# Round 0's finished blocks go back to the sorted buffer, are gathered as token tiles and stored by batches

**Trace summary.** The page is one execution under the profiler, slowest core; times in us unless marked ns, Lnnn a source line. Parts: engine busy times, 40 slices in busy tenths (PEclk is TensorE's granted clock), DMA queues, the critical chain, the costliest instruction groups (busy, mean ns, idle before and its releaser), DMA issues. The chain is left out here.

```text
span 220.1 us, 2694 instructions
## 1 busy us (share of the span) xinstructions
PE 179.7 (82%) x876; PEld 138.9 (63%) x876; DVE 120.5 (55%) x342; ACT 73.1 (33%) x158; POOL 80.8 (37%) x77
## 2 busy tenths in 40 slices
PE   8989899998949999589998895588399960499950
PEld 8958477891626758344876784477288850388830
DVE  2597999944885438403367968987318340013330
ACT  2265255429152322200332130222457400845200
POOL 0144070600804473400001203275004777766772
PEclk9999999996985999967999999998569996559995
DMA  6997970008999000000000000022921326922231
GB/s 211 338 366 204 314 307 6 0 3 205 183 152 188 0 3 1 0 0 0 3 0 0 0 0 0 3 98 97 291 72 51 112 107 175 390 86 98 102 112 48
DMA packets 23309, 23.80 MB, mean 108 GB/s; under 512 B 5088, under 2 KB 20960, under 8 KB 23040
## 3 DMA queue, kind: packets, MB, share of 16 engines
q1 hardware_dynamic: 21088, 17.57, 29.9%
q0 software_dynamic: 2208, 6.07, 7.6%
HBM read 13.57 MB, written 10.06 MB: 107 GB/s over the span
## 5 line engine op out<-in xcount | busy, mean ns | idle before, releaser
L1108 PE MATMUL bank<-ew_raw,m 128*128 x120 | 32.8, 404 | 0.0
L1108 PEld LDWEIGHTS bank<-ew_raw,m 128*128 128x128 f32 x120 | 22.5, 207 | 2.5
L337 POOL TENSOR_TENSOR vprod<-cc 128x512 f32<-128x512 f32 x4 | 7.0, 1738 | 45.6 <-DVE cc L640 45.6
L1089 PE MATMUL bank<-small,x_f 128*128 128x128 f32 x60 | 11.6, 324 | 14.7 <-ACT x_f L505 12.1
L363 POOL DMA_INDIRECT out_dram<-early x15 | 14.4, 960 | 19.0 <-DVE early L833 15.4
L833 DVE SCALAR_TENSOR_TENSOR v_sb<-bank,v_sb 128x256 f32<-128x256 f32 x15 | 6.6, 479 | 25.6 <-PE bank L1108 25.5
L350 POOL DMA_INDIRECT sorted_x<-x_rows,index x16 | 15.6, 973 | 11.3 <-DVE x_rows L787 6.7
L1089 PEld LDWEIGHTS bank<-small,x_f 128*128 128x128 f32 x60 | 8.4, 165 | 17.5 <-issue 16.1
L363 POOL DMA_INDIRECT out_dram<-v_sb x15 | 14.4, 960 | 6.1 <-DVE v_sb L833 3.3
L327 POOL TENSOR_TENSOR prod<-m 128x512 f32<-128x512 f32 x4 | 6.8, 1698 | 26.5 <-DVE m L640 26.5
L1039 PE MATMUL bank<-ctx_sb,inv 128*128 128x256 f32 x64 | 14.8, 384 | 0.0
(11 more groups left out here) (164 smaller groups left out, 371.3 us busy)
## 6 DMA issues: line engine op xcount, KB each, us to landing
sorted_x<-zero SPq DMA_DIRECT2D x4, 960.0 KB, 11.0
ctx_sb<-ctx_dram SPq DMA_DIRECT2D x4, 512.0 KB, 6.2
x_rows<-x_dram SPq DMA_DIRECT2D x4, 512.0 KB, 8.5
ew_raw<-ew_dram SPq DMA_DIRECT2D x1, 2048.0 KB, 13.6
early<-sorted_x SPq DMA_DIRECT2D x3, 520.0 KB, 4.7
v_sb<-sorted_x SPq DMA_DIRECT2D x3, 520.0 KB, 5.7
inv<-inv_table_dram SPq DMA_DIRECT2D x1, 1024.0 KB, 9.7
w_raw<-wqk_dram SPq DMA_DIRECT2D x1, 512.0 KB, 7.1
```

The costliest lines, as they stand in the source:

```text
L1089: mm = nc.tensor.transpose(block_ps[:, (n % 2 * C + c) * P:(n % 2 * C + c + 1) * P], normed[:, k % SLOTS, (n % 2 * C + c) * P:(n % 2 * C + ...
L1108: mm = matmul(ps, halves[k % SLOTS][:, (n % 2 * C + c) * P:(n % 2 * C + c + 1) * P], w, start=False, stop=(c == C - 1))
```

**Old kernel.**

| what | value |
| --- | --- |
| median of 3 runs | 222.53 us (222.52 to 223.81) |
| profiled execution, its time | 221.87 us |
| profiled execution, its span | 220.1 us |
| mean granted clock of TensorE | 0.894 |
| busy: PE / PEld / DVE / ACT / POOL | 179.7 / 138.9 / 120.5 / 73.1 / 80.8 us |

**Task.**

```python
x = x + tanh(g_xattn) * autocorrelation(layernorm(x), ctx, ctx)   # FFTs over the tokens, top 6 delays
h = layernorm(x)
probs = softmax(h @ router_w.T + router_b)
weights, top1 = max(probs), argmax(probs)
y = h @ expert_w[top1].T + expert_b[top1]
out = x + tanh(g_ffn) * y * weights
```

**Patch.** SP stores each group of round 0's finished blocks back into `sorted_x[0]`. POOL, after the scatter of round 1, waits for all four of these stores and gathers the eight token tiles by eight indirect DMAs into `x_rows`; SP then stores the two batches to `out` by two plain DMAs. The fifteen scatters of round 0's blocks to `out` are gone. Besides, calls stand in another order on every engine: on POOL the scatter of round 1 comes straight after that of round 0, on PE the ranks of round 1 before the first block, on DVE the probabilities and slots of round 1 before the first `blocks_final`; in the attention part several products, spectra and the router of round 0 move.

```diff
@@ -71,7 +71,7 @@
     block_done=PAIRS, norm_ok=BLOCKS, final_ok=BLOCKS,
     cspec_ok=1, corr_done=1, top_ok=1, topi_ok=1, lasti_ok=1, wmax_ok=1, exp_ok=1, below_ok=1, keep_ok=1,
     wr_ok=1, w_ok=1, wt_done=1, wt_ok=1, whalf_ok=1, wc_ok=3, wf_done=1, wfhi_ok=1, wflo_ok=1)
-ONCE = """table_in small_in rest_in wqk_in wvo_in inv_in cnt_in pick_in ew_in gate_ok cleared token_ok tables_in scattered0 scattered1 out_done tables_ok whi_ok wlo_ok pick_ok
+ONCE = """table_in small_in rest_in wqk_in wvo_in inv_in cnt_in pick_in ew_in gate_ok cleared token_ok tables_in scattered0 scattered1 returned gathered stored out_done tables_ok whi_ok wlo_ok pick_ok
     ebhi_ok eblo_ok ebpart_ok eb_ok zero_ok dc_ok bo_ok mean_done rw_ok""".split()
 
 
@@ -308,7 +308,14 @@
                 sp.wait_ge(s[f"scattered{r}"], 16 * TILES)
                 for g, (a, b) in enumerate(GROUPS):
                     sp.dma_start(xs[r][g], sorted_x[r][a * P:b * P].rearrange("(n p) w -> p n w", p=P)).then_inc(xs_in[r][g], 16)
-            sp.wait_ge(s["out_done"], 16 * 2 * BLOCKS)
+            for g, (a, b) in enumerate(GROUPS):
+                wait(sp, "final_ok", 0, b)
+                sp.dma_start(sorted_x[0][a * P:b * P].rearrange("(n p) w -> p n w", p=P), xs[0][g]).then_inc(s["returned"], 16)
+            sp.wait_ge(s["gathered"], 16 * TILES)
+            for b in range(2):
+                sp.dma_start(out[b * L:(b + 1) * L].rearrange("(s p) d -> p s d", p=P), x_sb[:, b]).then_inc(s["stored"], 16)
+            sp.wait_ge(s["stored"], 16 * 2)
+            sp.wait_ge(s["out_done"], 16 * BLOCKS)
 
         @block.gpsimd
         def _(pool):
@@ -363,29 +370,36 @@
                     pool.indirect_dma_start(out, bass.IndirectOffsetOnAxis(rows[:, TOKEN:].bitcast(U32), 0),
                                             rows[:, 0:D], None).then_inc(s["out_done"], 16)
 
+            def gather_tokens():
+
+                pool.wait_ge(s["scattered0"], 16 * TILES)
+                pool.wait_ge(s["returned"], 16 * len(GROUPS))
+                for t in range(TILES):
+                    pool.indirect_dma_start(x_rows[:, t // S, t % S], None, sorted_x[0],
+                                            bass.IndirectOffsetOnAxis(index[:, 0, t:t + 1], 0)).then_inc(s["gathered"], 16)
+
             pool.memset(zero[:, :], 0.0).then_inc(s["zero_ok"], 1)
             weights_low(0)
             weights_low(1)
             correlate(0)
             correlate(1)
+            correlate(2)
+            convolve(0)
+            correlate(3)
+            convolve(1)
             add_bias(0)
             add_bias(1)
-            correlate(2)
+            convolve(2)
             add_bias(2)
-            convolve(0)
             add_bias(3)
-            convolve(1)
-            correlate(3)
-            convolve(2)
             convolve(3)
             pool.wait_ge(s["cleared"], 96)
             pool.wait_ge(s["token_ok"], 2)
             sorted_tokens(0)
             scatter(0, range(TILES))
-            finish_blocks(0, range(0, 4))
             sorted_tokens(1)
             scatter(1, range(TILES))
-            finish_blocks(0, range(4, BLOCKS))
+            gather_tokens()
             finish_blocks(1, range(BLOCKS))
 
         @block.scalar
@@ -533,9 +547,9 @@
             c_spectrum(2)
             v_out(0)
             c_spectrum(3)
-            x_spectrum(2)
             log_root(3, "var_ok", "ln_ok", "rs_ok")
             normalise_x(3)
+            x_spectrum(2)
             gate()
             output_bias()
             act.copy(eb_sb[:, :], eb_raw).then_inc(s["ebhi_ok"], 1)
@@ -564,12 +578,12 @@
             log_root(2, "var2_ok", "ln2_ok", "rs2_ok")
             tokens_out(3)
             log_root(3, "var2_ok", "ln2_ok", "rs2_ok")
+            router(1)
             blocks_norm(0, 0)
             blocks_norm(0, 1)
             blocks_out(0, 0)
             blocks_norm(0, 2)
             blocks_out(0, 1)
-            router(1)
             blocks_norm(0, 3)
             blocks_out(0, 2)
             for k in range(3, PAIRS):
@@ -858,14 +872,14 @@
             correlation_spectra(0)
             router_weights()
             x_combinations(3)
-            split_biases()
             rank(0)
             weight_combinations(0)
             correlate(2)
+            split_biases()
             weights_low(0)
             convolve(0)
+            correlate(3)
             convolve(1)
-            correlate(3)
             correlation_spectra(1)
             rank(1)
             weight_combinations(1)
@@ -877,10 +891,10 @@
             token_variances(1)
             token_roots(0)
             token_roots(1)
+            router(0)
             convolve(3)
-            router(0)
+            probabilities(0)
             slots(0)
-            probabilities(0)
             residual(2)
             token_variances(2)
             token_roots(2)
@@ -888,9 +902,9 @@
             token_variances(3)
             token_roots(3)
             router(1)
+            probabilities(1)
+            slots(1)
             blocks_final(0, 0)
-            slots(1)
-            probabilities(1)
             blocks_final(0, 1)
             blocks_final(0, 2)
             for k in range(3, PAIRS):
@@ -940,16 +954,16 @@
                     wait(pe, "clo_ok", b - 1, c + 1)
                     transform(c_spec_ps[c], P, lambda k: cc[:, b % 2, k, c * P:(c + 1) * P], "cspec_done")
 
-            def k_spectrum(b):
+            def k_spectrum(b, chunks=range(C)):
                 pe.wait_ge(s["wlo_ok"], 1)
-                for m in range(C):
+                for m in chunks:
                     wait(pe, "k_ok", b - 1, 2 * m + 2)
                     wait(pe, "v_ok", (-1, -1, 0, 1)[b], 2 * m + 2)
                     project(k_ps[m], 0, m, b, "k_done")
 
-            def v_spectrum(b):
+            def v_spectrum(b, chunks=range(C)):
                 pe.wait_ge(s["wlo_ok"], 2)
-                for m in range(C):
+                for m in chunks:
                     wait(pe, "k_ok", (1, 2, 3, 3)[b], 2 * m + 2)
                     wait(pe, "v_ok", b - 1, 2 * m + 2)
                     project(v_ps[m], 1, m, b, "v_done")
@@ -1128,8 +1142,9 @@
             head_sums(0)
             x_spectrum(2, (1,))
             head_sums(1)
+            k_spectrum(2, (0,))
             correlations(0)
-            k_spectrum(2)
+            k_spectrum(2, (1,))
             q_spectrum(2)
             turn_weights(0)
             v_spectrum(1)
@@ -1141,8 +1156,9 @@
             spread_weights(1)
             v_spectrum(2)
             head_sums(2)
-            v_spectrum(3)
+            v_spectrum(3, (0,))
             head_sums(3)
+            v_spectrum(3, (1,))
             correlations(1)
             output_spectrum(0)
             back_to_time(0)
@@ -1165,11 +1181,11 @@
             logits(2)
             turn_tokens(3)
             logits(3)
+            ranks(1)
             first = experts_of_blocks(0)
             turn_blocks(0, 0)
             turn_blocks(0, 1)
             experts(0, 0, first)
-            ranks(1)
             turn_blocks(0, 2)
             experts(0, 1, first)
             turn_blocks(0, 3)
```

**Predicted.** It took POOL, waiting for round 0's stored blocks, to set the end: gathers from near 183, 29 us of issues to 212, about 1 us between them, 4.1 us tail, span near 217; predicted 219.2 us, range 215 to 222.5.

**After the run.** Faster: a run takes 7.2% less time than it did.

| | before | after |
| --- | --- | --- |
| median (lowest to highest, 4 runs each) | 222.53 us (221.38 to 223.81) | 207.0 us (205.35 to 208.56) |
| ratio, with its 95% interval | 1 | 0.9276 [0.9193, 0.9359] |
| profiled execution: its time / span | 221.87 / 220.1 us | 206.85 / 205.0 us |
| mean granted clock of TensorE | 0.894 | 0.932 |
| busy PE / POOL | 179.7 / 80.8 us | 172.5 / 73.8 us |

What follows compares the result with a forecast made beforehand.

Steps and rivals of the forecast that it cites:

- with ranks out of the way, and a little from the moves ahead, I put them at 178.5: End of round 0's expert results: final at 178.5 us in place of 180.1.
- round 1 would follow round 0 on PE without the idle stretch: Expert part on PE: round 1's scatter starts near 161, its load near 173, so PE runs on without idling.
- POOL would wait for the returned blocks: Gathers on POOL need all of round 0 stored; most of the 10 us PE gains is given back as waiting.
- 8 gathers and 15 scatters: POOL's last issues, from near 183: 23 x 1.26 = 29 us, to 212, plus about 1 us between issues.
- The last result to the first gather: Store of round 0's last group: 4 to 5 us, so gathering starts near 183.
- the tail: From POOL's last output scatter to the span's end: the same 4.1 us as before.
- PE would be done near 196: PE's end in the expert part: near 196 us, a gain of 10 us, no longer setting the end.
- The rival: Router 0 on DVE delays finals 2 us, return takes 7 us: gathers at 188, time near 224 us; slower 0.11.

**Why the prediction was wrong.**

The forecast was 219.2 us with 215 to 222.5, and the time fell to 207.0 us. The direction was right; the gain was almost five times the one forecast (15.5 against 3.3 us).

**The main cause of the measured outcome** is one that the forecast gave less than 2 us to: the new order of calls in the attention part, which closes two gaps of TensorE and keeps its clock at the upper level. With these orders alone the kernel took 210.5 us, 11.6 us less than the kernel before beside it, a ratio of 0.9468 [0.9145, 0.9791]. With all the rest of the change and the attention part as it was, it took 222.9 us, a ratio of 0.9951 [0.9862, 1.004].

**The step that failed** is "with ranks out of the way, and a little from the moves ahead, I put them at 178.5", on the end of round 0's results (180.1 before). They were final at 166.3. The forecast read no row of the attention part and so put its moves at next to nothing. But the page before had TensorE's granted clock at 5 to 7 tenths in four of its slices between 49 and 105 us, and a PE that is busy at the lower clock gets less done: a pair of 512-column products took 1.05 us from 66 to 70 us, and 0.62 us at the same place after. The two gaps were:

- Rank 0 on DVE, the search for the strongest delays of the first two batches, started at 60.8, 5.4 us after its input was there, behind a split of the expert biases that PE first read at 160.7. Moving only POOL's bias additions away from it shortened the split's first operation from 2.42 to 0.42 us, its second from 2.33 to 0.35 us, and the kernel took 217.9 us, 4.0 us less than the kernel before beside it (0.9844 [0.9718, 0.997]). Moving only the split gave 218.2 us, a gain that its interval does not set apart from none (0.9831 [0.9631, 1.0032]), since POOL's additions then fell on rank 0 (0.74 became 2.26 us, 0.68 became 2.72 us).
- Correlation 3, a product of spectra on DVE and POOL done behind convolution 1, let PE wait 2.5 us. Done ahead of it, with half a spectrum left over for PE to fill the gap, and nothing else changed, the kernel took 216.9 us, 4.6 us less (0.9807 [0.9669, 0.9945]).

The traces show that the first two of these three moves mend one and the same delay. From PE's first head sums, which stand ahead of every call that was moved, to the first output spectrum it is 57.8 us before. With the split late alone it is 6.3 us less, with the additions late alone 6.7, with correlation 3 early alone 6.7, and with all the attention orders 14.1, as in the changed kernel. The additions and correlation 3 sum to 13.4 us, so the traces leave 0.7 us to the split and to the other moves of the attention part, which were not run by themselves. The times alone can't show this: the single gains of 3.5, 4.0 and 4.6 us sum to 12.1 against 11.6 us together, with a scatter of some 3 us among the runs of each kernel.

The first output spectrum started 14.0 us earlier in the changed kernel, and that lead went through to the end almost whole: 13.7 us at the first block on PE, 13.8 us at round 0's last result, 14.4 us at POOL's last issue.

**The order of the expert part and the return** had the right mechanism, though not every size. The forecast said that round 1 would follow round 0 on PE without the idle stretch, that PE would then no longer set the end, and that POOL would wait for the returned blocks. In the changed kernel PE's wait between the rounds was 2.5 us where it had been 8.7, PE ended at 189.1 and POOL at 201.6; POOL waited until 172.8 and then issued 8 gathers and 15 scatters in 28.8 us (forecast 29, plus 1). The last result to the first gather took 6.5 us (forecast 4 to 5), the tail 3.4 us (4.1). Put together from its rows the end is 166.3 + 6.5 + 28.8 + 3.4 = 205.0 us, the span. So the sum had its terms, and one of them, its starting point, was mis-sized by 12 us.

Two readings beside the sum were off and did not enter it. The forecast had PE start on round 1 at 191.2 us in the kernel before; that is its second group of transposes, and the first stands at 188.35:

```profile
188.35 1.09 PE L1089 MATMUL bank<-small,x_f 128*128 128x128 f32 x4 [8.73 <-ACT x_f L505]
```

And "PE would be done near 196" is 15.8 us ahead of PE's end before (211.8), not the 10 us named as its gain. From the last result of round 0 to its own end PE took 31.7 us before and 22.8 us after, so 8.9 us is what the new order gave it.

**What the forecast did not price** is the return and gather against the scatters that they replace. It said that POOL's wait gives back most of what PE gains, but not that the return costs time in itself. With a scatter per block put back and all else of the change kept, the kernel took 201.0 us, against 207.0 us. The parts are then: attention orders -11.6 us; on top of them the expert orders with a scatter per block -9.3 us; return and gather +5.9 us. POOL's 15 scatters of round 0 could run from 157.5 on, while PE worked on the rest of round 0 and on round 1; the gathers can't begin before the last block is back in memory. Seven issues of 1.26 us are saved, 8.9 us, and POOL's last run of issues starts 15.3 us later.

**The rival**, that router 0 ahead of convolution 3 would delay the last batch by 2 us and that the return takes 7 us, came half true. From the first output spectrum to the first block on PE it is 56.0 us after and 55.7 us before, so there was no such delay in sum; the return, with 6.5 us, was nearer to the rival than to the forecast.

**What to carry to other kernels.**

A busy share near full does not tell how much TensorE gets done when its clock falls: read PE's busy row together with the granted clock, and where the clock is low look just ahead of it for the wait. Price every move in a diff by the row that waits for it, also where it seems a shuffle, and list the operations that last much longer than their equals; here the clue was an operation that took 2.4 us and needs 0.4 us by itself. And before work on the last engine is bundled to save issues, ask when it may start: fewer issues that must all come after the last input can end later than more of them that start at once, as here (201.6 against 195.1 us).

**What the runs showed of the hardware that was not expected.**

- VectorE operations on SBUF took three to seven times as long beside a GpSimd tensor_tensor: 0.42 became 2.42 us, 0.35 became 2.33, 0.74 became 2.26, 0.68 became 2.72. They look held until the GpSimd operation ends, and not slowed by a factor: in the kernel before the two GpSimd additions ended at 57.7 and 60.3 us, the two VectorE operations at 58.0 and 60.4; with only the split of the biases moved late, at 59.4 and 62.1 against 59.9 and 62.7. GpSimd itself loses little (a pair of its bias additions took 4.88 and 5.13 us so, and 4.68 us elsewhere). The Trainium skill, GPSIMD Engine Reference, section Key points, states that GpSimd shares its SBUF interfaces with VectorE, and that they contend when VectorE runs in a two-port mode or reads two inputs from SBUF. The rows agree: of the operations that suffered, the tensor_tensor, the scalar_tensor_tensor and the masked sum read two tensors from SBUF (for the tensor_scalar, 0.35 to 2.33 us, no row shows its mode); the operation of rank 0 that reads PSUM took its usual 0.72 us as POOL's additions began.
- The lower clock after short waits: after 2.8 us of waiting, a pair of 512-column products took 1.22 us in place of 0.73, and the granted clock was 0.56 of full from 66.0 to 71.5 us. A wait of 2.5 us cost about 3 us more in the work behind it: in the three kernels that had this wait in front of the last head sums, these and the second correlation took 8.5 to 8.6 us together, in the kernel without it 5.5 us. The Trainium skill, TensorE: Matmul & The Clock Gate, Part 1, has it that the throttled state is the default and activity releases it; the rows agree in that both low stretches follow a wait. But one fall did not repeat: the first correlation took 5.29 us for its 8 products in the kernel before (granted clock 0.69 from 49.5 to 55.0 us), and 3.59 us in the three kernels that change one move behind it, with the same wait of 0.6 us in front. So the same code differed by 1.7 us in one of four launches; in the kernel before it was hidden in DVE's delay, as rank 0 started at 60.8 us there and at 60.9 us in the kernel with only correlation 3 early.
- A store of 520 KB to memory took 8.0 us to land in the changed kernel, a load of the same size 4.7 us. The first of these stores were issued at 159.8 us, right behind the four loads of round 1 (157.4 to 159.7), so whether the direction or that queue made them slower is not shown.
